# Carrying the last scans of one head into the next: a fused decoder's software pipeline, re-ordered at its seam

## The chip, the core and the metric

The kernel runs on one core of a Trainium2 chip. The metric is the device time of one launch in microseconds (us). The engines are TensorE (PE in the profile, PEld for its weight loads), VectorE (DVE), ScalarE (ACT), GpSimd (POOL) and SyncE (SP), which here only issues DMAs. Each engine works through its own list of instructions in order; semaphores are all that holds one against another.

## What is computed

A two-layer decoder with a norm behind each of its six sublayers, over 32 sequences of 256 tokens with 256 features, and 120 context tokens each, all in float32:

```
x = layernorm(x + random_features(x))              # norm 1
x = layernorm(x + cross_attention(x, ctx))         # norm 2, 16 heads
x = layernorm(x + cycles(x))                       # norm 3: 3 times x += coupling(x) * twist(x)
x = layernorm(x + mamba(x))                        # norm 4
x = layernorm(x + gated(x, ctx))                   # norm 5
x = layernorm(x + experts(x))                      # norm 6: 8 experts, the best one chosen
```

The mamba sublayer makes 512 channels out of 256 features, convolves them along the tokens (4 taps), and runs for each of 16 states a recurrence `h = a_t * h + b_t` over the tokens; the states are summed, multiplied by a gate and projected back.

```
xc = silu(conv(x_ssm) + conv_b);  delta = softplus(xc);  a = exp(delta * A)
h  = a_t * h + xc_t * xc_t        # 16 states for each channel
y  = xc * sum(h) * silu(res) + D * xc;   out = y @ W_out.T
```

## The kernel before

**Tiling.** The 32 sequences are taken in 16 groups of two (`G = 16`), which the code calls heads of the pipeline: 512 tokens, as four tiles of 128 (`NT`). The 512 mamba channels are four blocks of 128 (`IC`); one scan instruction runs one state of one block over all 512 tokens. A group's mamba so has 64 scans, and `PLAN` orders them with four output steps: output step c turns the summed states of block c into input for the out-projection, and is placed behind the fifth scan of the next block; the last is step 68, at the end.

**Pipeline.** One turn of the loop handles parts of four groups at once: `f` (its cross attention and the three cycles), `m` (its mamba), `b` (gated sublayer and experts) and `nxt` (random features, keys and values, first norm's sum). The next turn takes the group that was `f` as its `m`, and so on. Two turns lead in, thirteen are a hardware loop, one more follows, then `drain` (mamba of the last group beside the experts of the one before) and `last_turn`.

**Order.** The order of the work in each engine's list is written by hand: `turn` for PE, `turn_` for VectorE, ScalarE and GpSimd. `states(m, k)` on VectorE runs the plan up to step k; `decays(m, k)` on ScalarE makes the exponentials that the scans read, up to 12 scans ahead (`RING`), and ahead of each block the square of the convolved input, into a PSUM bank that the scans read (`SQUARE_AT` says before which exponential). GpSimd's `add_states` adds each scan's result to the block's sum, up to 6 scans behind (`HRING`), and multiplies by the gate.

In a turn, VectorE begins with the fourth norm of `b` (`ln4_sum`, `ln4_apply`), whose input is complete once PE has done the last quarter of the out-projection (`mamba_out(b, 3, 4)`). It goes on with the convolutions of `m` for the first two and the last two blocks (`convolve`) and the maxima of `f`'s attention scores (`maxima`; PE's `scores` work in three PSUM banks and wait for them). Then come the scans, with everything else between them: the experts' weighted sums (`combine`, 16 tiles in pairs; two banks, so that PE's `experts(k)` waits for the sum of tile k - 2), the rotations of the three cycles (`rotate`, two in each cycle, each behind four matmul layers with ScalarE's functions between), the first norm's sum of `nxt`. At the end stand all of the scans and output step 3, the third cycle's rotations, the third norm, the applies of the first, third and sixth norms.

On PE the third cycle (`cycle(f, 2 * NB)`) follows the last experts; then come three quarters of the out-projection and the transposes of the rotated rows (`rotate_back`). The next turn begins with `rotate_back` of the other half, the last quarter of the out-projection, the transposes of the first and third norms, and then in turns the in-projection of `m` (`mamba_in`, eight blocks j, four PSUM places) and the scores of `f`. ScalarE follows with the copies out of PSUM.

The first norm reads `x0` (the group's rows, loaded by SP) and writes `x12`, which the second and third norms use too; GpSimd's `add_bias` then adds a bias to it in `x12`. SP loads the next rows into `x0` when the first norm has been applied (`x_free`).

## Time and profile before

| | us |
|---|---|
| three runs | 3034.12, 3043.29, 3048.86 |
| median | 3043.29 |
| the profiled execution's own time | 3045.47 |
| its span, first to last instruction | 3043.7 |
| granted TensorE clock over the span | 0.871 |

| engine | busy us | share of the span |
|---|---|---|
| PE | 2534.7 | 83% |
| DVE | 2427.9 | 80% |
| ACT | 1783.1 | 59% |
| POOL | 1489.1 | 49% |

All times below come from that one profiled execution. A share is an average over stages in which different engines set the pace. "Idle before" in a row is the time that the engine stood still ahead of the group, and the name behind the arrow is what ended it.

### The profile page before, as it was taken

How to read it: one execution, taken by the hardware profiler on the slowest of the kernel's cores; microseconds unless marked ns; L12 is line 12 of the kernel's file. 1: busy time of each engine (PE TensorE's matmuls, PEld its weight loads, DVE VectorE, ACT ScalarE, POOL GpSimd, SP SyncE). 2: the span in 40 equal slices, each digit the busy share in tenths (PEclk: the TensorE clock that was granted, in tenths of full speed). 3: DMA queues.
4: the chain of work that ended last, by engine and by line, in shares of the span. 5: the costliest groups of instructions: out<-in, count | busy, mean ns of one | idle time of the engine just before them, and what ended most of it. 6: DMA issues, size and time to landing. Idle time of an engine off the chain costs nothing.

```text
span 3043.7 us, 41553 instructions
## 1 busy us (share of the span) xinstructions
PE 2534.7 (83%) x11020; PEld 1467.6 (48%) x11020; DVE 2427.9 (80%) x4128; ACT 1783.1 (59%) x3174; POOL 1489.1 (49%) x1159
## 2 busy tenths in 40 slices
PE   6986898979889787888979888897978989787566
PEld 3544454545445454445545444454545545454333
DVE  2257888897878889788888978788797888978794
ACT  1557574756647475665747566474665747566631
POOL 1036364555536365454646545354563645545470
PEclk7867899888989899898998979888898988988787
DMA  3000000000000000000000000000000000000000
GB/s 133 11 8 11 14 11 15 17 14 7 10 20 11 15 14 4 21 10 16 16 15 14 4 21 10 15 17 14 14 4 21 10 15 7 7 7 1 14 0 14
DMA packets 16837, 45.63 MB, mean 15 GB/s; under 512 B 2248, under 2 KB 7056, under 8 KB 16400
## 3 DMA queue, kind: packets, MB, share of 16 engines
q1 hardware_dynamic: 16656, 43.96, 4.3%
q14 instruction: 159, 1.30, 0.1%
q8 instruction: 22, 0.36, 0.0%
HBM read 35.57 MB, written 8.39 MB: 14 GB/s over the span
## 4 chain that ended last, share of the span: by engine, by line
PE 51%; DVE 23%; issue 14%; ACT 9%; DVEq 2%; ACTq 0%; POOL 0%; DMA 0%; SPq 0%; POOLq 0%
PE bank L535 49%; DVE h_ring L1094 10%; DVE x L1204 3%; DVE ln_stats L386 2%; ACT a_ring L1531 2%; DVE smax L1006 1%; ACT L1383 1%; PE bank L412 1%; DVE x L404 1%; DVE soft L1073 1%; ACT gate L1477 1%; ACT L1537 1%; DVE xpad L1100 1%; DVE ln_mv L390 1%; ACT spare L1467 1%
## 5 line engine op out<-in xcount | busy, mean ns | idle before, releaser
L1753 POOL TENSOR_TENSOR ysum<-ysum,h_ring 128x512 f32<-128x512 f32 x896 | 1155.2, 1289 | 538.2 <-DVE h_ring L1094 474.6
L1094 DVE TENSOR_TENSOR_SCAN h_ring<-a_ring,bank 128x512 f32<-128x512 f32 x1024 | 1171.3, 1198 | 49.9 <-ACT bank L1526 25.2
L1531 ACT ACTIVATE a_ring<-soft,decay 128x510 f32<-128x510 f32 x1024 | 669.5, 715 | 157.0 <-DVE h_ring L1094 156.6
L535 PE MATMUL bank<-w_expert_w,x45T 128*128 128x512 f32 x1024 | 527.4, 661 | 184.3 <-DVE x L1204 180.9
L535 PEld LDWEIGHTS bank<-w_expert_w,x45T 128*128 128x128 f32 x1024 | 208.2, 211 | 466.3 <-DVE x L1204 240.6
L1740 POOL TENSOR_TENSOR soft<-xc,soft 128x512 f32<-128x512 f32 x64 | 81.0, 1276 | 657.3 <-ACT soft L1509 657.3
L535 PE MATMUL bank<-x3T,w_winT 128*128 128x512 f32 x512 | 298.1, 719 | 41.0 <-ACT x3T L418 29.0
L1006 DVE TENSOR_REDUCE smax<-bank 128x4 f32<-128x480 f32 x256 | 156.2, 651 | 141.8 <-PE bank L535 141.8
L535 PE MATMUL bank<-qT,kmask 32*120 32x256 f32 x1024 | 212.4, 508 | 48.8 <-ACT spare L1430 39.8
L535 PE MATMUL bank<-spare,w_cn_w 128*128 128x256 f32 x768 | 218.3, 409 | 36.7 <-ACT spare L1463 22.5
L1204 DVE SCALAR_TENSOR_TENSOR x<-bank,weight,x 128x256 f32<-128x256 f32 x512 | 213.2, 472 | 23.4 <-PE bank L535 22.1
L397 ACT ACTIVATE ln_logv<-ln_mv,eps 128x4 f32<-128x4 f32 x96 | 28.3, 295 | 303.7 <-DVE ln_mv L390 232.9
L1753 POOL TENSOR_TENSOR ysum<-h_ring 128x512 f32<-128x512 f32 x64 | 81.5, 1273 | 253.9 <-DVE h_ring L1094 253.7
L535 PEld LDWEIGHTS bank<-x3T,w_winT 128*128 128x128 f32 x512 | 106.8, 225 | 170.4 <-issue 115.7
L535 PE MATMUL bank<-kmask,qT 32*128 32x240 f32 x1024 | 150.4, 414 | 46.0 <-DVE smax L1006 45.2
L1430 ACT ACTIVATE spare<-bank 120x512 f32<-120x512 f32 x256 | 138.4, 593 | 85.3 <-PE bank L535 85.1
L535 PEld LDWEIGHTS bank<-spare,w_cn_w 128*128 128x128 f32 x768 | 132.1, 193 | 105.8 <-ACT spare L1463 37.4
L535 PE MATMUL bank<-x12T,w_cn_w 128*128 128x256 f32 x768 | 180.1, 385 | 2.4 <-ACT x12T L1416 2.4
L412 PE MATMUL bank<-w_ident,x 128*128 128x128 f32 x640 | 128.4, 329 | 53.5 <-DVE x L404 49.6
L535 PEld LDWEIGHTS bank<-x12T,w_cn_w 128*128 128x128 f32 x768 | 146.1, 192 | 40.3 <-issue 20.1
L1463 ACT ACTIVATE spare<-bank,w_columns 128x256 f32<-128x256 f32 x192 | 80.4, 471 | 138.3 <-PE bank L535 138.0
L535 PEld LDWEIGHTS bank<-kmask,qT 32*128 32x128 f32 x1024 | 94.2, 197 | 129.3 <-DVE smax L1006 83.8
(146 smaller groups left out, 3877.2 us busy)
## 6 DMA issues: line engine op xcount, KB each, us to landing
x0T<-in_xT SPq DMA_DIRECT2D x16, 512.0 KB, 3.3
x<-in_x SPq DMA_DIRECT2D x16, 512.0 KB, 4.6
out<-x SPq DMA_DIRECT2D x16, 512.0 KB, 3.2
ctxT<-in_ctxT SPq DMA_DIRECT2D x16, 240.0 KB, 2.6
ctxTb<-in_ctxT SPq DMA_DIRECT2D x16, 240.0 KB, 2.6
ctxb<-in_ctx SPq DMA_DIRECT2D x16, 240.0 KB, 3.1
w_expert_w<-in_expert_w SPq DMA_DIRECT2D x1, 2048.0 KB
w_winT<-in_winT SPq DMA_DIRECT2D x1, 1024.0 KB
```

The lines of the kernel that those rows point to most:

```text
L386: n.chain.then(v.bn_stats(n.stats[:, t, :], n.sum[:, t, :]))
L390: last = v.bn_aggr(n.mv[:, t, :], n.stats[:, t, :])
L412: last = pe.transpose(banks[c][:, t * P:(t + 1) * P], n.x[:, t, c * P:(c + 1) * P], ident[:, :])
L535: return pe.matmul(o, l, r, start=start, stop=stop)
L1006: v.tensor_reduce(smax[:, t, :].rearrange("p (e r h) -> p r e h", e=DC, r=4)[:, r, :, :], bank[u % 3][:, 0:480].rearrange("p (e h k) -> p ...
L1094: scanned.then(v.tensor_tensor_scan(h_ring[:, k % HRING, :], a_ring[:, k % RING, :, :].rearrange("p b s -> p (b s)"), xc2, 0.0, ALU.mult, ...
L1204: v.scalar_tensor_tensor(out=acc[:, t, :], in0=banks[s % len(banks)][:, e * D:(e + 1) * D], scalar=weight[:, t, x:x + 1], in1=acc[:, t, :] ...
L1430: a.activation(probs[:, s % 4, :, :].rearrange("p k s -> p (k s)"), bank[s % 3][0:KEYS, :], ACT.Exp, scale=1.0 / np.sqrt(DK)).then_inc(pro ...
L1463: a.activation(h1[:, b, r, :], bank[b][:, r * S:(r + 1) * S], ACT.Gelu, bias=col("cn_b1", r)).then_inc(l1_ready.sem, 1)
L1531: a.activation(a_ring[:, k % RING, :, 1:S], delta[:, c, :].rearrange("p (b s) -> p b s", b=NB)[:, :, 1:S], ACT.Exp, scale=decay[:, k:k + 1 ...
L1740: p.tensor_tensor(out=delta[:, c, :], in0=xc[:, c, :], in1=soft[:, c, :], op=ALU.add)\
L1753: p.tensor_tensor(out=total, in0=first, in1=h_ring[:, k % HRING, :], op=ALU.add)\
```

## The change

- The plan's last seven steps (six scans and output step 3) of a group are no longer run at the end of its turn but at the head of the next (`CARRY = 6`): the six scans first, then the first convolution of the next group, then the output step. The remaining scans, expert sums and the first norm's sum are dealt out anew.
- PE's last quarter of the out-projection goes behind the first scores; the transposes of the fourth norm, some blocks of the in-projection and some scores change places. VectorE's fourth norm stands behind the output step and the first maxima; ScalarE's part of it stands behind the first silu and the fourth block's copy, and the softplus and the fourth norm's copies come right behind.
- The third cycle begins after experts 12 and 13; experts 14 and 15 stand behind its second and third layers. ScalarE does the last six exponentials behind the cycle, and the last block's square two exponentials earlier.
- The first norm is applied in place, in `x0`, half of it ahead of the third norm's sum; its transposes go tile by tile. GpSimd's bias add writes `x12` out of `x0`, and waits until the third norm's sum has read `x12`; SP waits for that add before it loads the next rows.
- The drain is ordered in the same way.

```diff
-SQUARE_AT = (0, 18, 36, 59)
+SQUARE_AT = (0, 18, 36, 57)
+CARRY = 6
...
-        n1, n2, n3 = Norm("ln1", x12, x12T, x0), ...
+        n1, n2, n3 = Norm("ln1", x0, x12T), ...
...
             def x_free(g):
-                sp.wait_ge(n1.x_ready.sem, n1.x_ready.at(g, NT))
+                sp.wait_ge(x1b_ready.sem, x1b_ready.at(g, 1))
...
+        def norm_turn_tiles(pe, n, g, banks):
+            for t in range(NT):
+                pe.wait_ge(n.x_ready.sem, n.x_ready.at(g, t + 1))
+                for c in range(DC):
+                    last = pe.transpose(banks[c][:, t * P:(t + 1) * P], n.x[:, t, c * P:(c + 1) * P], ident[:, :])
+                    if t == NT - 1:
+                        last.then_inc(n.turned.sem, 1)
...
# PE
-            def cycle(f, s):
+            def cycle(f, s, b=None):
...
+                    if b is not None and n in (2, 3):
+                        experts(b, 12 + n, 13 + n)
...
             def turn(f, m, b, nxt):
                 if m is not None:
                     rotate_back(m, 1)
-                if b is not None:
-                    mamba_out(b, IC - 1, IC)
                 if f is not None:
-                    norm_turn(pe, n1, f, TURN1)
+                    norm_turn_tiles(pe, n1, f, TURN1)
...
                     scores(f, 0, 1)
+                if b is not None:
+                    mamba_out(b, IC - 1, IC)
                 if m is not None:
                     mamba_in(m, b, 3, 4)
                 if f is not None:
                     scores(f, 1, 2)
+                if m is not None:
+                    mamba_in(m, b, 4, 5)
                 if b is not None:
                     pe.wait_ge(n4.x_ready.sem, n4.x_ready.at(b, NT))
                     norm_turn(pe, n4, b, MB)
-                if m is not None:
-                    mamba_in(m, b, 4, 5)
                 if f is not None:
                     scores(f, 2, 3)
+                if m is not None:
+                    mamba_in(m, b, 5, 6)
                 if b is not None:
                     gated_in(b)
                 if f is not None:
-                    scores(f, 3, 4)
-                if m is not None:
-                    mamba_in(m, b, 5, 6)
-                if f is not None:
-                    scores(f, 4, 5)
+                    scores(f, 3, 5)
...
                 if b is not None:
-                    experts(b, 12, 16)
+                    experts(b, 12, 14)
                 if f is not None:
-                    cycle(f, 2 * NB)
+                    cycle(f, 2 * NB, b)
...
# VectorE
             def turn_(f, m, b, nxt):
+                states(b, len(PLAN) - 1)
+                if m is not None:
+                    convolve(m, 0)
+                states(b, len(PLAN))
+                if f is not None:
+                    maxima(f, 0, 1)
                 if b is not None:
                     ln4_sum(b)
                     ln4_apply(b)
-                if m is not None:
-                    convolve(m, 0)
                 if f is not None:
-                    maxima(f, 0, 2)
+                    maxima(f, 1, 2)
...
                     combine(b, 8, 10)
+                states(m, 47)
+                if b is not None:
+                    combine(b, 10, 12)
                 states(m, 50)
-                if b is not None:
-                    combine(b, 10, 12)
-                states(m, 52)
                 if nxt is not None:
                     ln1_sum(nxt)
-                states(m, 54)
+                states(m, 52)
                 if b is not None:
                     combine(b, 12, 14)
-                states(m, len(PLAN) - 1)
+                states(m, 57)
                 if b is not None:
                     combine(b, 14, 16)
                     ln6_stats(b)
+                states(m, len(PLAN) - 1 - CARRY)
                 if f is not None:
                     rotate(f, 4)
                     rotate(f, 5)
-                states(m, len(PLAN))
+                if nxt is not None:
+                    norm_apply(v, n1, nxt, 0, 2)
                 if f is not None:
                     ln3_sum(f)
                 if nxt is not None:
-                    norm_apply(v, n1, nxt)
+                    norm_apply(v, n1, nxt, 2, NT)
...
# ScalarE
-                if b is not None:
-                    norm_rstd(a, n4, b)
                 if m is not None:
                     mamba_in(m, 0, 2)
                 if f is not None:
                     queries(f)
                 if m is not None:
-                    mamba_in(m, 2, IC)
-                if b is not None:
-                    norm_copy(a, n4, b, MB)
-                if m is not None:
+                    mamba_in(m, 2, 3)
                     silu()
                     silu_conv(m, 0, 2)
                     nat()
+                    mamba_in(m, 3, IC)
+                if b is not None:
+                    norm_rstd(a, n4, b)
+                if m is not None:
                     softplus(m, 0, 2)
+                if b is not None:
+                    norm_copy(a, n4, b, MB)
...
-                decays(m, STEPS)
+                decays(m, STEPS - CARRY)
                 if f is not None:
                     cycle(f, 2 * NB)
                     nat()
                 if nxt is not None:
                     norm_rstd(a, n1, nxt)
+                decays(m, STEPS)
...
# GpSimd
-            def add_bias(g):
+            def add_bias(g, m):
+                if m is not None:
+                    p.wait_ge(n3.sum_ready.sem, n3.sum_ready.at(m, 2))
```

## Rows read from the trace of the kernel before

**Rows 1.** The page's busy times (us, share, instructions) and one DMA issue (KB, us).

```profile
PE 2534.7 (83%) x11020; PEld 1467.6 (48%) x11020; DVE 2427.9 (80%) x4128; ACT 1783.1 (59%) x3174; POOL 1489.1 (49%) x1159
...
x<-in_x SPq DMA_DIRECT2D x16, 512.0 KB, 4.6
```

**Rows 2.** Stretches: from:to, length, busy us by engine, granted clock, DMA.

```profile
360.52:2692.69 2332.17, 2007.53 (x8945) 1165.16 (x8945) 1964.77 (x3329) 1444.03 (x2574) 1205.35 (x933) 0.90 0.04 13
...
1522.55:1574.24 51.69, 39.08 (x129) 24.01 (x128) 50.19 (x93) 23.36 (x40) 30.52 (x24) 0.89 0.00 1
1574.24:1610.90 36.66, 32.08 (x128) 16.90 (x127) 25.03 (x52) 21.71 (x35) 8.08 (x6) 0.92 0.08 29
...
1527.60:1533.00 5.40, 5.40 (x9) 2.36 (x10) 5.40 (x6) 3.73 (x6) 3.61 (x3) 0.68 0.00 0
```

**Rows 3.** DVE's timeline, tail: start, us, instruction, count, [idle before <- what ended it].

```profile
1527.86 6.76 DVE L1094 TENSOR_TENSOR_SCAN h_ring<-a_ring,bank 128x512 f32<-128x512 f32 x6
...
1562.67 0.66 DVE L1047 TENSOR_TENSOR qT<-couple,x12T 128x256 f32<-128x256 f32 x1
1563.25 1.48 DVE L1048 TENSOR_TENSOR qT<-couple,x12T 128x256 f32<-128x256 f32 x1
...
1566.91 0.75 DVE L1100 SCALAR_TENSOR_TENSOR xpad<-ysum,w_columns,xc 128x512 f32<-128x512 f32 x1
1568.55 1.29 DVE L379 TENSOR_TENSOR spare<-bank,x 128x512 f32<-128x512 f32 x2 [0.89 <-PE bank L719]
...
1574.15 1.38 DVE L1225 TENSOR_SCALAR x<-x,ln_mv,ln_rstd 128x256 f32<-128x256 f32 x4
```

**Rows 4.** DVE's timeline, head.

```profile
1578.52 1.90 DVE L1133 TENSOR_SCALAR x<-bank,ln_mv,ln_rstd 128x256 f32<-128x256 f32 x4 [0.61 <-ACT ln_rstd L399]
1582.47 0.88 DVE L1071 TENSOR_SCALAR soft<-xpad,w_columns 128x512 f32<-128x512 f32 x2 [2.05 <-ACT xpad L1489]
1583.27 4.06 DVE L1073 SCALAR_TENSOR_TENSOR soft<-xpad,w_columns,soft 128x512 f32<-128x512 f32 x6
...
1606.31 1.22 DVE L1006 TENSOR_REDUCE smax<-bank 128x4 f32<-128x480 f32 x2 [0.60 <-PE bank L535]
```

**Rows 5.** PE's timeline: experts 10 and 11, 12 and 13, third cycle, out-projection.

```profile
1527.60 5.40 PE L535 MATMUL bank<-w_expert_w,x45T 128*128 128x512 f32 x8 [3.76 <-DVE x L1204]
...
1536.29 3.60 PE L535 MATMUL bank<-w_expert_w,x45T 128*128 128x512 f32 x8
...
1550.56 3.62 PE L535 MATMUL bank<-x12T,w_cn_w 128*128 128x256 f32 x16
...
1568.79 1.89 PE L535 MATMUL bank<-w_woutT,xpad 128*128 128x256 f32 x8
```

**Rows 6.** ACT's timeline: the third cycle's last coupling, the softplus.

```profile
1559.55 0.60 ACT L1482 ACTIVATE couple<-gate,base,gate_scale 128x256 f32<-128x256 f32 x1
...
1596.56 1.15 ACT L1506 ACTIVATE soft<-xc 128x512 f32<-128x512 f32 x2
```

**Rows 7.** A stretch of the drain; two lines' durations (min/median/max ns, first and last start).

```profile
2965.57 8.30 POOL L1753 TENSOR_TENSOR ysum<-ysum,h_ring 128x512 f32<-128x512 f32 x6
...
2970.35 5.01 DVE L1225 TENSOR_SCALAR x<-x,ln_mv,ln_rstd 128x256 f32<-128x256 f32 x4
...
L1073 DVE SCALAR_TENSOR_TENSOR soft<-xpad,w_columns,soft x192: 740/745/749, 166.4 to 2853.9; 128x512 f32<-128x512 f32 x192
...
L1753 POOL TENSOR_TENSOR ysum<-ysum,h_ring x896: 1261/1270/1730, 201.3 to 2972.6; 128x512 f32<-128x512 f32 x180
```

**Rows 8.** POOL's timeline over tail and head.

```profile
1529.23 8.02 POOL L1753 TENSOR_TENSOR ysum<-ysum,h_ring 128x512 f32<-128x512 f32 x6 [5.73 <-DVE h_ring L1094]
...
1563.13 1.33 POOL L1758 TENSOR_TENSOR ysum<-ysum,res 128x512 f32<-128x512 f32 x1
1598.31 2.49 POOL L1740 TENSOR_TENSOR soft<-xc,soft 128x512 f32<-128x512 f32 x2 [33.85 <-ACT soft L1509]
...
1605.19 1.27 POOL L1729 TENSOR_TENSOR sqsum<-feats 128x512 f32<-128x512 f32 x1
```

More of the change, by code:

```diff
@@ L399, in norm_rstd, with norm_apply @@
             a.activation(n.rstd[:, :], n.logv[:, :], ACT.Exp, scale=-0.5).then_inc(n.rstd_ready.sem, 1)
-        def norm_apply(v, n, g):
+        def norm_apply(v, n, g, t0=0, t1=NT):
             v.wait_ge(n.rstd_ready.sem, n.rstd_ready.at(g, 1))
-            for t in range(NT):
+            for t in range(t0, t1):
                 v.tensor_scalar(n.x[:, t, :], n.sum[:, t, :], n.mv[:, t, 0:1], n.rstd[:, t:t + 1],
@@ L924, in turn @@
                 if b is not None:
-                    experts(b, 12, 16)
+                    experts(b, 12, 14)
                 if f is not None:
-                    cycle(f, 2 * NB)
+                    cycle(f, 2 * NB, b)
+                elif b is not None:
+                    experts(b, 14, 16)
                 if m is not None:
@@ L1110, in states @@
                     scanned.start(v, g)
+                scanned.g = g
                 while scanned.n < upto:
@@ L1296, in turn_ @@
                     combine(b, 8, 10)
-                states(m, 50)
+                states(m, 47)
                 if b is not None:
                     combine(b, 10, 12)
-                states(m, 52)
+                states(m, 50)
                 if nxt is not None:
                     ln1_sum(nxt)
-                states(m, 54)
+                states(m, 52)
                 if b is not None:
                     combine(b, 12, 14)
-                states(m, len(PLAN) - 1)
+                states(m, 57)
                 if b is not None:
@@ L1325, in drain @@
             def drain(m, b):
+                states(b, len(PLAN) - 1)
+                convolve(m, 0)
+                states(b, len(PLAN))
                 ln4_sum(b)
                 ln4_apply(b)
-                convolve(m, 0)
                 convolve(m, 2)
@@ L1573, in turn_ @@
                 if m is not None:
-                    mamba_in(m, 2, IC)
+                    mamba_in(m, 2, 3)
+                    silu()
+                    silu_conv(m, 0, 2)
+                    nat()
+                    mamba_in(m, 3, IC)
+                if b is not None:
+                    norm_rstd(a, n4, b)
+                if m is not None:
+                    softplus(m, 0, 2)
                 if b is not None:
@@ L1577, in turn_ @@
                 if m is not None:
-                    silu()
-                    silu_conv(m, 0, 2)
-                    nat()
-                    softplus(m, 0, 2)
                     decays(m, 6)
@@ L1655, in turn_ @@
                     norm_rstd(a, n1, nxt)
+                decays(m, STEPS)
+                if b is not None:
+                    norm_rstd(a, n6, b)
                 if f is not None:
                     norm_rstd(a, n3, f)
-                if b is not None:
-                    norm_rstd(a, n6, b)
             def drain(m, b):
                 norm_copy(a, n3, m, TURN)
-                norm_rstd(a, n4, b)
-                mamba_in(m, 0, IC)
-                norm_copy(a, n4, b, MB)
+                mamba_in(m, 0, 3)
                 silu()
@@ L1669, in drain @@
                 nat()
+                mamba_in(m, 3, IC)
+                norm_rstd(a, n4, b)
                 softplus(m, 0, 2)
+                norm_copy(a, n4, b, MB)
                 decays(m, 12)
@@ L1686, in drain @@
                 copy_weights(b)
-                decays(m, 60)
+                decays(m, 58)
                 norm_rstd(a, n6, b)
@@ L1763, in turn_ @@
                 if f is not None:
-                    add_bias(f)
+                    add_bias(f, m)
                 if nxt is not None:
```

2 lines of the change are left out of this document (1 added, 1 removed).

## The prediction

> **What bounds it now.** I read the share of each engine first [rows 1]: TensorE (PE) and VectorE (DVE) are both busy some eight tenths, so neither share decides, and the stages have to be taken apart. The stretches do that [rows 2]. From the first scan of one mamba head to that of the next takes 179.4 us on average (2332.17 / 13). I cut out of one turn two neighbouring stretches that the change touches. The tail, from the second cycle's first rotation to the end of the third norm's apply (1522.55 to 1574.24), has DVE busy 50.19 of 51.69 us: DVE sets its end. The head, from there to the next head's first scan (1574.24 to 1610.90), has DVE busy only 25.03 of 36.66 us and PE 32.08: there DVE mostly waits for PE. The third stretch, back to the rotation, holds no edited step. On DVE each stretch begins where the one before ends, so the turn changes by what tail and head change.
>
> The DVE timeline of the tail [rows 3] shows what fills it: scans back to back, six in 6.76 us, between the experts' sums. Only 0.89 us before the third norm's sum is a wait. The head's timeline [rows 4] shows one norm's apply, two convolutions and sixteen maxima, with waits between.
>
> **The tail, part by part.** Six scans go out of it: 6.7 us, as the six of 1527.86 up to the next instruction. The output step goes out: 0.7. The first norm, now written in place, no longer waits until the third norm has read its residual, so two of its tiles stand in the 0.89 us wait: 0.9. Together 8.3 us [rows 3].
>
> Against that stands one new wait. The sum of experts 10 and 11 now comes after three scans, at about 1531.2, but their matmuls begin at 1527.60, when an earlier sum has freed the banks, and end at 1533.0 [rows 5]; the second tile is late, by 1.4 us. What is behind it on DVE, the scans and the rotations, waits too. Gain: 8.3 - 1.4 = 6.9 us, so the third apply ends near 1567.3.
>
> Two things must stay hidden for this. The third cycle is put among the last experts: on PE it can begin when experts 12 and 13 end, at 1539.9 [rows 5]. Before, it lasted 9.6 us from its first matmul, 1550.56, to its last coupling on ScalarE (ACT), 1560.15 [rows 5, 6]; two experts inside add at most 2 x 1.8. That is 1553.1, and the rotations are wanted at 1562.67 - 6.7 + 1.4 = 1557.4 [rows 3]. The cover is 4.3 us, and each microsecond beyond it would cost one. ACT has the last chunk's square and its exponential ahead of the cycle, and that square waits for scan 47, now at about 1537.7. ACT is free for the cycle a square, an exponential and a table change later, about when its first matmuls end (1541.7); what it is later comes off the cover. Loading x waits for POOL's bias add instead of DVE's apply. Its transfer lands 4.6 us after issue [rows 1], and its reader stands at the end of the turn; queued behind it on SP is only a load that waits for the fifth norm anyway. No DMA is added. That is nothing, and if the cover went it would be those 4.6 us.
>
> **The head, part by part.** I count from the end of the third apply. The last norm's apply: 1.3 [rows 3]. Six scans: 6.7, to 8.0; PE has by then filled the first two blocks. Convolution of two blocks: 0.88 + 4.06, about 4.9 [rows 4], to 12.9. Output step 0.7, to 13.6. Now PE, with this out step ahead of it in its queue, does eight matmuls of 1.9 us [rows 5] and the fourth block of the in-projection, as long; ACT, whose wait for the convolution now stands ahead of it, copies it (0.6, half of its pair of 1.15 on the same shape [rows 6]) and makes the fourth norm's factor (0.6, the wait before 1578.52 [rows 4]): 5.1 with a hop between each, to 18.7. DVE fits two maxima and the norm's statistics in and then waits; the next maxima stand behind that wait. Apply 1.9, two maxima 1.2, the second convolution 4.9: 26.7. Then the six pairs of maxima that are left: a pair with its score matmuls is 1.82 apart (0.60 + 1.22 [rows 4]), five steps make 9.1, a block of the in-projection in between 1.0, the last pair 1.2, and 0.8 until the first scan: 12.1. So 38.8 us against 36.66: the head gives 2.1 back, and a turn would still gain 4.8.
>
> **What the port takes.** This sum leaves one thing out. POOL adds the states, and while it works, some DVE instructions stretch. At 2970.35 four apply instructions that take 1.38 us elsewhere took 5.01: POOL ran add upon add (2965.57), and one of them got through for each add [rows 3, 7]. In the tail a rotation's multiply took 1.48 us while POOL's multiply of 1563.13 ran [rows 3, 8]. Scans, whose second input is in PSUM, keep their time beside the adds (1527.86 against 1529.23 [rows 3, 8]). The convolution reads two tensors from SBUF, as the rotation does. All 192 of its accumulating instructions took 740 to 749 ns [rows 7], because POOL is idle then: its adds end at 1564.46 and it begins again at 1598.31, behind both convolutions [rows 8]. The change ends this twice.
>
> The first convolution now follows six scans at once. POOL's six adds are 1.34 us apart (8.02 / 6) and the multiply is 1.33 [rows 8]; they begin one scan late and end about 3.8 us after the last scan. In that time three convolution instructions get through, and five of 0.67 follow: 7.9 instead of 4.9, so +3.0. The second convolution now comes 3.1 us (apply and maxima) after the fourth norm's factor. ACT goes from this factor straight to the softplus, a pair of 1.15 and half of a second like it [rows 6], so POOL's two deltas, bias add and squares, six instructions in 8.15 us (1598.31 to 1606.46 [rows 8]), begin 1.8 us after it, and 6.8 us of them are left. Five convolution instructions get through, and two of them hold POOL itself by some 0.45 each (its longest add is 1730 ns against 1270 [rows 7]). Then three are left: 6.8 + 0.9 + 0.6 + 2.0 = 10.3 instead of 4.9, so +5.4.
>
> No row shows a held convolution; the bounds are 0 and 8.4 us, and I take 8.4, because rotation and apply, the nearest rows, were held in full. The Trainium skill, page "SBUF — State Buffer", section "Who interferes with whom", has VectorE and GpSimd share a port pair that one holds for a whole instruction, and names VectorE instructions with two SBUF inputs among those that need it. By that rule the convolutions are held; without it a turn would gain 4.8 us.
>
> **The sum.** Head 38.8 + 8.4 = 47.2, so +10.5; tail -6.9; a turn +3.6 us. Fifteen turns hand six scans on, the last into the drain, whose order is the same and which I count alike. 15 x 3.6 = 54 us on the profiled execution's 3045.47: 3099 us. That execution is 2 us above the median of the runs. I leave two terms of about 1 us out against each other. This turn's 178.49 us are 0.9 below the mean, mostly by a short head. And PE's clock: PE waits about 4 us for the output step and 6 us for the second convolution's maxima. After a wait of 3.76 us the eight matmuls of 1527.60 took 5.40 us, at a granted clock of 0.68, that is mostly at the lower level of 1.2 GHz, against 3.60 for the like eight of 1536.29 [rows 2, 5]; two such drops are 0 to 3.6 us.
>
> **The rivals.** *Faster: the scans fall into DVE's waits.* If POOL's work slips past the convolutions, or VectorE gets the port first, a turn gains 4.8: 3045 - 72 = 2973 us; with the first hold alone, 3.0, it gains 1.8: 3018. It decides from holds under 4.8 us in all. For it speaks that DVE is idle 11.6 us in the head; against it, that both overlaps follow from the written order. The Trainium skill, page "Perfetto Trace Analysis", section "Optimization Strategy", has interleaving of regimes with different busiest engines pay; this rival is what that would give. Chance 0.2.
>
> *No change.* Holds of about 4 to 6 us cancel the gain: 3045. Chance 0.12.
>
> *Much slower: the clock.* Both new PE waits bring the lower level, +3.6 more: 15 x 7.2 = 108, 3153 us. For it speaks the row of 1527.60; against, that DVE, not PE, sets most of the new head. Chance 0.15.
>
> My forecast, 3099, holds 0.53, with 3060 to 3135 as its own range. For 8 in 10 I take 3005 to 3150: it cuts the full gain and the worst of the clock. About 0.5%, some 15 us, is what a measurement of this kernel can tell from no change. Faster by more: 0.2; within: 0.12; slower: 0.68.
>
> **What would show it.** In the changed kernel's trace: a tail of about 45 us; accumulating convolution instructions with a maximum of 1.4 to 2.9 us instead of 749 ns; DVE's first convolution beginning while POOL still adds; POOL's deltas beginning before the second convolution; a head near 47 us with PE waits before the last out-projection and before the fourth score group. Should the convolution's maximum stay under 0.8 us, the port step is wrong and the kernel is faster. Should the rotations wait for the coupling, the cover was too thin, and the tail gains less.

## The result, and the profile after

The changed kernel is slower: 3190.4 us median (3183.51 to 3199.26, four runs) against 3043.29, a ratio of 1.0507, 95% interval 1.0478 to 1.0537. The forecast was slower, at 3099 us with 3150 as the upper end; the time lies 40 us beyond that end. The profiled execution took 3186.54 us, 141 more than the one of before.

The page's busy times, and four stretches (from:to, length, busy us by engine, granted clock, DMA): thirteen turns, the tail and the head of one turn, and a part of that head.

```profile
PE 2604.2 (82%) x11020; PEld 1518.9 (48%) x11020; DVE 2576.6 (81%) x4128; ACT 1769.8 (56%) x3174; POOL 1506.6 (47%) x1159
```

```profile
373.43:2837.25 2463.82, 2077.03 (x8943) 1214.26 (x8944) 2097.03 (x3329) 1432.51 (x2574) 1219.66 (x933) 0.86 0.04 12
1407.81:1453.93 46.12, 35.59 (x122) 22.80 (x121) 44.03 (x86) 22.58 (x40) 21.60 (x17) 0.90 0.00 1
1453.93:1506.47 52.54, 39.95 (x134) 20.81 (x133) 40.09 (x59) 21.77 (x36) 18.19 (x13) 0.80 0.05 20
1488.88:1499.12 10.24, 6.57 (x19) 3.52 (x20) 5.88 (x10) 2.35 (x4) 0.00 (x0) 0.50 0.00 0
```

A turn takes 189.5 us (2463.82 / 13) against 179.4 [rows 2]. The tail is shorter, 46.12 us against 51.69, and the head longer, 52.54 against 36.66. The granted clock over that head is 0.80 (0.92 before), and in the last stretch 0.50, the lower of the two levels, 1.2 GHz.

DVE's timeline in this tail and head (start, us, instruction, count, [idle before <- what ended it]):

```profile
1418.39 1.27 DVE L1217 SCALAR_TENSOR_TENSOR x<-bank,weight,x 128x256 f32<-128x256 f32 x3 [1.47 <-PE bank L545]
...
1443.39 1.16 DVE L1059 TENSOR_TENSOR qT<-couple,x12T 128x256 f32<-128x256 f32 x1
1444.47 1.48 DVE L1060 TENSOR_TENSOR qT<-couple,x12T 128x256 f32<-128x256 f32 x1
...
1455.86 6.78 DVE L1106 TENSOR_TENSOR_SCAN h_ring<-a_ring,bank 128x512 f32<-128x512 f32 x6 [0.64 <-issue]
1463.62 1.95 DVE L1083 TENSOR_SCALAR soft<-xpad,w_columns 128x512 f32<-128x512 f32 x2 [0.99 <-ACT xpad L1510]
1465.49 5.07 DVE L1085 SCALAR_TENSOR_TENSOR soft<-xpad,w_columns,soft 128x512 f32<-128x512 f32 x6
...
1480.71 3.93 DVE L1083 TENSOR_SCALAR soft<-xpad,w_columns 128x512 f32<-128x512 f32 x2
1484.56 6.63 DVE L1085 SCALAR_TENSOR_TENSOR soft<-xpad,w_columns,soft 128x512 f32<-128x512 f32 x6
1491.11 1.21 DVE L1018 TENSOR_REDUCE smax<-bank 128x4 f32<-128x480 f32 x2
1493.81 1.22 DVE L1018 TENSOR_REDUCE smax<-bank 128x4 f32<-128x480 f32 x2 [1.49 <-PE bank L545]
...
1500.77 1.22 DVE L1018 TENSOR_REDUCE smax<-bank 128x4 f32<-128x480 f32 x2 [3.03 <-PE bank L545]
```

The two convolutions (L1083 and L1085 together) took 6.9 and 10.5 us where they took 4.9 [rows 4]. POOL's timeline shows what ran beside them: the carried scans' adds and the gate's multiply beside the first; the deltas, the bias add and the squares beside the second.

```profile
1457.24 8.04 POOL L1780 TENSOR_TENSOR ysum<-ysum,h_ring 128x512 f32<-128x512 f32 x6 [11.57 <-DVE h_ring L1106]
1465.36 1.33 POOL L1785 TENSOR_TENSOR ysum<-ysum,res 128x512 f32<-128x512 f32 x1
1479.37 2.50 POOL L1767 TENSOR_TENSOR soft<-xc,soft 128x512 f32<-128x512 f32 x2 [12.67 <-ACT soft L1530]
1481.83 2.53 POOL L1761 TENSOR_TENSOR x<-x,w_rows 128x1024 f32<-128x1024 f32 x1
1484.32 2.67 POOL L1751 TENSOR_TENSOR feats<-x0T 128x512 f32<-128x512 f32 x2
1487.06 1.59 POOL L1754 TENSOR_TENSOR sqsum<-feats 128x512 f32<-128x512 f32 x1
```

PE's timeline of the same head, from the last out-projection on:

```profile
1471.28 3.29 PE L545 MATMUL bank<-w_woutT,xpad 128*128 128x256 f32 x8 [2.15 <-DVE xpad L1112]
1474.35 2.32 PE L545 MATMUL bank<-x3T,w_winT 128*128 128x512 f32 x4
...
1491.81 1.97 PE L545 MATMUL bank<-kmask,qT 32*128 32x240 f32 x8 [6.02 <-DVE smax L1018]
1494.52 1.97 PE L545 MATMUL bank<-kmask,qT 32*128 32x240 f32 x8 [0.74 <-DVE smax L1018]
1496.42 3.31 PE L545 MATMUL bank<-x3T,w_winT 128*128 128x512 f32 x4
1499.66 1.08 PE L545 MATMUL bank<-kmask,qT 32*128 32x240 f32 x8
```

PE waits 2.15 us for the output step and then needs 3.29 us for the out-projection that took 1.89 [rows 5]. It waits 6.02 us for the maxima behind the second convolution, and then a pair of scores takes 1.97 us instead of 1.08: the pairs of maxima come 2.7 us apart instead of 1.82. Where the clock is back, at 1499.66, the scores take 1.08 again.

### The profile page after: what moved, and what is told of

The parts are those of the page before. It is cut to its first block, busy times and chain, and to the rows that moved or that the text cites. A ratio compares the mean times of both kernels' runs of the same rounds, so it can differ in the third digit from the quotient of the medians.

```text
span 3184.7 us, 41484 instructions
## 1 busy us (share of the span) xinstructions
PE 2604.2 (82%) x11020; PEld 1518.9 (48%) x11020; DVE 2576.6 (81%) x4128; ACT 1769.8 (56%) x3174; POOL 1506.6 (47%) x1159
## 2 busy tenths in 40 slices
DMA packets 16837, 45.63 MB, mean 14 GB/s; under 512 B 2248, under 2 KB 7056, under 8 KB 16400
## 4 chain that ended last, share of the span: by engine, by line
PE 50%; DVE 24%; issue 15%; ACT 10%; DVEq 1%; ACTq 0%; DMA 0%; POOL 0%; SPq 0%; POOLq 0%
PE bank L545 49%; DVE h_ring L1106 7%; DVE x L1217 2%; DVE soft L1085 2%; DVE smax L1018 2%; ACT a_ring L1552 2%; ACT L1404 2%; DVE x L405 1%; DVE ln_stats L387 1%; DVE qT L1060 1%; DVE soft L1083 1%; ACT gate L1498 1%; DVE qT L1059 1%; DVE x L1146 1%; PE bank L413 1%
## 5 line engine op out<-in xcount | busy, mean ns | idle before, releaser
L1552 ACT ACTIVATE a_ring<-soft,decay 128x510 f32<-128x510 f32 x1024 | 661.2, 714 | 59.7 <-DVE h_ring L1106 59.5
L545 PE MATMUL bank<-w_expert_w,x45T 128*128 128x512 f32 x1024 | 499.9, 630 | 108.0 <-DVE x L1217 104.6
L545 PEld LDWEIGHTS bank<-w_expert_w,x45T 128*128 128x128 f32 x1024 | 199.6, 201 | 354.1 <-issue 195.6
L545 PE MATMUL bank<-x3T,w_winT 128*128 128x512 f32 x512 | 326.9, 779 | 30.4 <-ACT x3T L428 23.8
L545 PE MATMUL bank<-kmask,qT 32*128 32x240 f32 x1024 | 179.1, 478 | 130.1 <-DVE smax L1018 128.0
L545 PEld LDWEIGHTS bank<-kmask,qT 32*128 32x128 f32 x1024 | 110.9, 232 | 216.0 <-DVE smax L1018 146.3
L545 PEld LDWEIGHTS bank<-x3T,w_winT 128*128 128x128 f32 x512 | 120.5, 251 | 179.7 <-issue 136.0
L545 PE MATMUL bank<-w_woutT,xpad 128*128 128x256 f32 x512 | 142.4, 440 | 52.0 <-DVE xpad L1112 52.0
L1085 DVE SCALAR_TENSOR_TENSOR soft<-xpad,w_columns,soft 128x512 f32<-128x512 f32 x192 | 184.2, 1023 | 0.0
```

What stands on the lines that cost most here:

```text
L545: return pe.matmul(o, l, r, start=start, stop=stop)
L1085: step = v.scalar_tensor_tensor(out=o, in0=x, scalar=w, in1=o, op0=ALU.mult, op1=ALU.add)
L1552: a.activation(a_ring[:, k % RING, :, 1:S], delta[:, c, :].rearrange("p (b s) -> p b s", b=NB)[:, :, 1:S], ACT.Exp, scale=decay[:, k:k + 1 ...
```

## The experiments

Theory: a turn's loss is the two holds of the convolutions by POOL, and on top of them TensorE's lower clock behind the waits that the new order and the holds make for PE. Rivals: the carried scans themselves cost what they bring; or PE's clock is a bystander.

For every run I measured tail and head as the prediction cuts them, and averaged them over the twelve pairs of tail and head that lie wholly in the loop, so these means differ a little from the single turn of [rows 2]. "Second convolution" gives when it begins, counted from the head's start, and how long it lasts; "low clock" is the part of the head in which the granted clock was 0.50. Ratios are to the kernel before, run on the same chip, with 95% intervals.

| kernel | tail | head | second convolution | low clock | turn | median us | ratio |
|---|---|---|---|---|---|---|---|
| before | 52.10 | 37.69 | 19.17, 4.85 | 9.1 | 179.42 | 3043.29 | |
| after | 45.85 | 54.10 | 27.54, 10.48 | 25.5 | 189.75 | 3190.4 | 1.0507 |
| 1 POOL behind the convolution | 46.51 | 46.07 | 27.29, 4.85 | 15.9 | 182.08 | 3083.82 | 1.0111 (1.0077 to 1.0145) |
| 2 twelve fills | 48.08 | 51.18 | 25.04, 10.49 | 10.8 | 188.80 | 3173.49 | 1.0423 (1.0376 to 1.0469) |
| 3 nothing carried | 62.55 | 48.97 | 22.77, 10.48 | 19.7 | 201.39 | 3364.57 | 1.1029 (1.0991 to 1.1067) |
| 4 both 1 and 2 | 48.28 | 46.63 | 25.41, 4.85 | 4.6 | 184.27 | 3116.54 | 1.0230 (1.0193 to 1.0267) |
| 5 1 and three fills | 46.12 | 44.12 | 25.56, 4.85 | 8.7 | 179.70 | 3061.56 | 1.0069 (1.0037 to 1.0100) |
| 6 block in the wait | 46.56 | 41.96 | 23.70, 4.85 | 10.6 | 179.16 | 3018.65 | 0.9937 (0.9906 to 0.9967) |
| 7 only the fourth norm later | 51.24 | 48.00 | 22.40, 10.48 | 16.6 | 188.00 | 3196.75 | 1.0525 (1.0485 to 1.0565) |
| 8 before, with the hold | 52.24 | 47.37 | 18.98, 10.55 | 20.2 | 189.60 | 3185.73 | 1.0477 (1.0436 to 1.0517) |
| 9 7 with POOL behind | 51.26 | 41.31 | 22.48, 4.85 | 10.6 | 181.46 | 3107.24 | 1.0196 (1.0140 to 1.0252) |
| 10 6, taps apart | 45.63 | 43.68 | 23.59, 12.23 | 11.5 | 183.16 | 3096.80 | 1.0146 (1.0112 to 1.0179) |
| 11 before, taps apart | 51.83 | 37.80 | 18.36, 11.01 | 8.2 | 182.16 | 3085.81 | 1.0116 (1.0082 to 1.0149) |
| 12 10, nothing carried | 51.12 | 43.13 | 22.47, 12.24 | 12.4 | 187.75 | 3172.31 | 1.0396 (1.0362 to 1.0429) |

In 10 to 12 the second convolution's time includes the maxima between its taps.

### 1. POOL's work behind the second convolution

```diff
             def turn_(f, m, nxt):      # GpSimd
                 if m is not None:
+                    p.wait_ge(conv_ready.sem, conv_ready.at(m, IC))
                     deltas(m, 0, 2)
```

> The changed kernel, with POOL's two deltas, its bias add and its squares let go only behind the second convolution. Theory (that convolution is held by POOL's instructions, and the long PE wait behind it brings the lower clock): the convolution falls from 10.5 to 4.9 us, which is 5.6 us a turn, and the 15.3 us from its end to the next first scan fall to about 12.1 at the full clock; 8.8 us a turn over 15 turns, 3060 us. If only the hold is a cost and the clock stays low: 3106. Rival (the second convolution's length lies beside other work, or the deltas are wanted sooner): 3190 or more.

Measured 3083.82 us, between the theory's two numbers. The convolution is back at 4.85 us in every turn. POOL's first delta now ends its wait on DVE's last tap:

```profile
1619.62 2.49 POOL L1767 TENSOR_TENSOR soft<-xc,soft 128x512 f32<-128x512 f32 x2 [19.04 <-DVE soft L1085]
```

The head falls by 8.0 us: 5.6 are the hold, 2.4 came with it, as the low clock went from 25.5 to 15.9 us of the head. So this hold costs 8.0 us of the head with what comes with it, and something besides it remains.

### 2. Further matmuls in PE's waits

```diff
+            def fill(b, to, k):
+                if b is not None:
+                    for _ in range(k):
+                        mm(bank[to][:, :], ident[:, :], expert_w[:, 0, 0:2 * D], True, True)
...
+                fill(b, 5, 2)                      # ahead of rotate_back(f, 0)
...
+                    fill(b, 5, 2)                  # in norm_turn_tiles(n1), ahead of tile 2
...
+                    fill(b, 2, 1)                  # ahead of mamba_in(m, b, 0, 2)
...
+                    fill(b, 2, 2)                  # ahead of mamba_out(b, IC - 1, IC)
...
+                    pe.wait_ge(smax_ready.sem, smax_ready.at(f, 4))
+                    fill(b, 0, 5)                  # ahead of scores(f, 3, 5)
```

> The changed kernel, with twelve further matmuls of 512 columns a turn, whose results nobody reads, put into PE's new waits: two ahead of the last rotations' transposes, two inside the first norm's transposes, one ahead of the in-projection, two ahead of the last out-projection, five ahead of the fourth score group. Theory (the 5 to 8 us that the head is longer than the sum of its steps come from TensorE's lower clock behind these waits): PE stays at the full clock, the head falls from 52.5 to 55.3 us to about 48, 5 to 7 us a turn, 3085 to 3115 us, with both convolutions held as before. Rival (the head is set by DVE's and POOL's work and PE's clock is a bystander): 3190 or, with more PE work, slower.

Measured 3173.49 us: the expected time was missed. The fills that stand in the tail lengthened it by 2.2 us, and in ten of the twelve heads the clock fell again behind the second convolution, in two of these only briefly (heads of 49.3 us). But two heads kept it from there to their end (47.8 and 48.0 us), and that allows the cleanest comparison of the study: two turns of one execution, the same instructions in the same order. One such head and one of the others as stretches:

```profile
887.00:935.04 48.04, 42.35 (x159) 21.38 (x157) 40.77 (x59) 21.84 (x36) 18.21 (x13) 0.97 0.06 23
1452.16:1504.90 52.74, 46.42 (x158) 23.64 (x157) 40.95 (x58) 21.70 (x35) 18.71 (x13) 0.86 0.06 21
```

And PE's timeline behind the second convolution, first in the one, then in the other:

```profile
925.30 1.08 PE L547 MATMUL bank<-kmask,qT 32*128 32x240 f32 x8 [0.74 <-DVE smax L1031]
926.31 1.98 PE L547 MATMUL bank<-x3T,w_winT 128*128 128x512 f32 x4
928.22 1.08 PE L547 MATMUL bank<-kmask,qT 32*128 32x240 f32 x8
...
1490.03 1.75 PE L547 MATMUL bank<-kmask,qT 32*128 32x240 f32 x8 [0.74 <-DVE smax L1031]
1491.71 3.78 PE L547 MATMUL bank<-x3T,w_winT 128*128 128x512 f32 x4
1495.42 1.97 PE L547 MATMUL bank<-kmask,qT 32*128 32x240 f32 x8
```

At a clock of 0.97 the head takes 48.04 us, at 0.86 it takes 52.74: 4.7 us of clock, with the holds the same in both. So a head with both holds and nearly the full clock takes 48.0, where the prediction put 47.2.

### 3. Nothing carried

```diff
-CARRY = 6
+CARRY = 0
...
-                decays(m, STEPS)      # ScalarE, behind the cycle: all are done ahead of it now
```

> The changed kernel with none of the six scans carried into the next head; the output step there, the third cycle among the experts, the later fourth norm and the first norm in place stay. Theory (holds and clock): the tail gets its 6.7 us back, the head loses them and the first convolution's hold of 2.1 us, while the second convolution's hold of 5.6 us and the low clock stay: about 2 us a turn less, 3160 us. Rival (the six carried scans are what costs): within 30 us of the kernel before, 3043.

Measured 3364.57 us: both expectations missed. The head says what was asked: with no scan in it, it still takes 49.0 us, 11 more than before. The tail shows a circle that I had not seen. ScalarE's exponentials run at most 12 scans ahead, and with all of them ahead of the cycle, the cycle's functions wait for late scans; experts 14 and 15 stand behind the cycle's layers on PE, and DVE's next scans behind the experts' sums. PE's and DVE's timelines:

```profile
1705.92 3.78 PE L545 MATMUL bank<-spare,w_cn_w 128*128 128x256 f32 x8 [6.65 <-ACT spare L1484]
```

```profile
1712.13 0.48 DVE L1217 SCALAR_TENSOR_TENSOR x<-bank,weight,x 128x256 f32<-128x256 f32 x1 [5.83 <-PE bank L545]
...
1729.01 1.20 DVE L1059 TENSOR_TENSOR qT<-couple,x12T 128x256 f32<-128x256 f32 x1
```

So the third cycle among the experts needs the carry; the two cannot be judged apart in this way, and run 7 takes both out.

### 4. Runs 1 and 2 together

> Both edits of the first two runs at once: POOL's deltas, bias add and squares behind the second convolution, and the twelve further matmuls. Theory: the hold of 5.6 us and the low clock's 5 to 7 us go together, some 12 us a turn, 3010 us, faster than the kernel before. Rival (both take away the same time, since the clock falls only behind the wait that the hold makes): no faster than the first of the two alone, 3060.

Measured 3116.54 us, slower than run 1 alone, as the rival has it. But the reason is not the rival's. With the second convolution at 4.85 us, the five fills ahead of the fourth scores had no wait to lie in: behind that convolution the head takes 16.4 us (46.63 - 25.41 - 4.85), against 13.9 in run 1. The low clock is down to 4.6 us, and the second convolution begins 1.9 us earlier than in run 1. The five fills spoil this run as a test of either theory; run 5 leaves them out.

### 5. Run 1 and the three fills ahead of the second convolution

> The changed kernel with POOL's work behind the second convolution, as in the first run, and of the further matmuls only the three ahead of that convolution: one ahead of the in-projection, two ahead of the last out-projection. (In the run with all twelve, the five ahead of the fourth scores had no wait left to fall into, since the convolution's hold was gone.) Theory (the clock term is real): the out-projection and the block behind it run at the full clock, the second convolution begins 25.0 us into the head as in the runs with fills, the head is about 42 us against 45 to 47, and the time is 3035 to 3050 us. Rival (the clock is a bystander): no faster than 3084.

Measured 3061.56 us, 12 above the expected range. In a turn that keeps its clock the head is 41.99 us, and in one that does not 46.07:

```profile
857.24:899.23 41.99, 36.57 (x140) 18.72 (x139) 35.31 (x59) 21.78 (x36) 17.56 (x13) 0.96 0.07 26
1388.20:1434.27 46.07, 39.97 (x139) 20.82 (x139) 35.32 (x60) 21.64 (x35) 17.57 (x13) 0.87 0.06 23
```

The first is 24.97 us to the second convolution, 4.85 for it and 12.18 from there to the first scan. The prediction's working has 24.8 and 12.1. Five heads of the twelve are below 43 us; the others are 2.5 to 4.4 us longer than the first. Against the kernel before on the same chip, run 1 stood at 1.0111 and this one stands at 1.0069, some 13 us less, by three matmuls a turn whose results nobody reads; the two intervals overlap, and the two heads shown, of one execution, are the stronger evidence against the bystander.

### 6. Useful work in PE's wait

```diff
-                if b is not None:
-                    mamba_out(b, IC - 1, IC)
                 if m is not None:
                     mamba_in(m, b, 3, 4)
+                if b is not None:
+                    mamba_out(b, IC - 1, IC)
                 if f is not None:
                     scores(f, 1, 2)
...
                 if b is not None:                 # VectorE
                     ln4_sum(b)
-                    ln4_apply(b)
                 if f is not None:
                     maxima(f, 1, 2)
+                if b is not None:
+                    ln4_apply(b)
...
+                    a.wait_ge(n4.sub_ready.sem, n4.sub_ready.at(b, 2))   # ScalarE, ahead of mamba_in(m, 3, IC)
```

and the edit of run 1.

> The changed kernel with POOL's work behind the second convolution and useful work in PE's wait: the in-projection's fourth block goes ahead of the last out-projection on PE, the second scores go right behind it, their maxima between the fourth norm's statistics and its apply, and ACT's copy of the fourth block waits for the out-projection, whose input it overwrites. Theory (the wait for the output step costs a block, an apply chain and the clock): the head falls to 40 to 42 us, the tail stays at 46, a turn is about 176 us, and the time 2990 to 3030 us, under the kernel before. Rival (the order matters little once the hold is gone): 3070 to 3090.

Measured 3018.65 us, in the expected range: the only kernel of the study that is faster than the one before, by a small 0.6% (interval 0.3% to 0.9%). Its profiled execution was its slowest, 3043.99 us, and the table's means are from that one. The block now lies in the wait, of which 0.32 us is left in this turn of PE's timeline:

```profile
1760.05 1.98 PE L545 MATMUL bank<-x3T,w_winT 128*128 128x512 f32 x4
1762.35 1.99 PE L545 MATMUL bank<-w_woutT,xpad 128*128 128x256 f32 x8 [0.32 <-DVE xpad L1112]
```

### 7. Only the fourth norm later

```diff
-CARRY = 6
+CARRY = 0
...
-                    experts(b, 12, 14)
+                    experts(b, 12, 16)
                 if f is not None:
-                    cycle(f, 2 * NB, b)
+                    cycle(f, 2 * NB)
```

and the sums of the tail on VectorE in the order of before.

> The changed kernel with nothing carried, the third cycle behind the experts again and the tail's sums in the order of before; the output step in the head, the later fourth norm and the first norm in place stay. Theory (what costs is that the fourth norm's later place puts the second convolution beside POOL's work and PE before waits): with no scans in it the head is still 48 to 50 us against 37 before, and the tail about 51: 11 us a turn more, 3190 to 3220 us. Rival (the six carried scans are what costs, by their own time and their hold on the first convolution): within 30 us of 3043.

Measured 3196.75 us, as the theory had it, and the same as the full change. The tail is 51.2 us, the head 48.0. So what this run keeps is enough for the whole loss: the output step in the head, the later place of the fourth norm with the order of PE and ScalarE that goes with it, and the first norm in place. The second convolution lies beside POOL's deltas here (10.48 us) and not in run 9 (4.85), so the hold is one part of that loss; the steps that are kept were not run one by one. The carry and the third cycle's move together take 5.4 us out of the tail, put 6.1 into the head, and so neither caused the loss nor made up for any of it.

### 8. The hold in the kernel before

```diff
             def turn_(f, m, nxt):      # GpSimd, in the kernel before
+                if f is not None and m is not None:
+                    p.wait_ge(smax_ready.sem, smax_ready.at(f, 4))
+                    for k in range(6):
+                        p.tensor_tensor(out=h_ring[:, k, :], in0=expert_w[:, 0, 0:T], in1=expert_w[:, 0, 0:T],
+                                        op=ALU.add)
                 if m is not None:
                     deltas(m, 0, 2)
```

> The kernel before with six further adds of 512 columns on POOL, whose results nobody reads, let go by the second pair of maxima, that is together with the second convolution. They measure the hold by itself. Theory: one convolution instruction gets through for each POOL add, the convolution goes from 4.9 to about 10.4 us, and the head grows by that 5.6 us and by up to 3 more where PE, waiting for the maxima behind it, falls to the lower clock: 3130 to 3175 us. Rival (the hold is an accident of the changed order, or its time lies beside PE's work): 3045 to 3060.

Measured 3185.73 us, 11 above the expected range. DVE's, POOL's and PE's timelines of one head:

```profile
1861.23 1.66 DVE L1071 TENSOR_SCALAR soft<-xpad,w_columns 128x512 f32<-128x512 f32 x2
1862.81 8.97 DVE L1073 SCALAR_TENSOR_TENSOR soft<-xpad,w_columns,soft 128x512 f32<-128x512 f32 x6
```

```profile
1861.39 8.18 POOL L1764 TENSOR_TENSOR h_ring<-w_expert_w 128x512 f32<-128x512 f32 x6 [27.76 <-DVE smax L1006]
```

```profile
1872.41 1.97 PE L535 MATMUL bank<-kmask,qT 32*128 32x240 f32 x8 [6.67 <-DVE smax L1006]
```

Nothing else of the kernel is changed, and 8.18 us of POOL's adds, with the first delta right behind them, beside one convolution cost 9.7 us of head (47.37 against 37.69): the convolution grows by 5.7, and the rest comes with the clock, which is low for 20.2 us of the head instead of 9.1. In the head shown all of DVE's waits behind that convolution end on PE's scores. The hold, with what it does to PE behind it, is enough by itself to make a loss as large as that of the change.

### 9. Run 7 with POOL's work behind the second convolution

The edit of run 1 on the kernel of run 7.

> The run with only the fourth norm later (nothing carried, third cycle behind the experts) with POOL's work behind the second convolution. Theory: the hold of 5.6 us and about 3 us of low clock behind it go, the head falls from 47.9 to about 39.3 us with the tail at 51.1, a turn is about 179 us: 3040 to 3075 us, level with the kernel before and no slower than the first run, 3084, which carries the six scans. Then the carry by itself is worth nothing: what the tail saves is spent in the head. Rival (the carry is worth the 5 us by which the tail is shorter): 3084 plus 75, about 3160 us.

Measured 3107.24 us (3085.82 to 3121.27): neither the theory's range nor the rival's number. In the profiled executions, 3085.82 here and 3088.66 in run 1, tail and head make 92.57 us here and 92.58 there: the carry, with the third cycle's place, takes 4.75 us out of the tail and puts 4.76 into the head. Up to the second convolution DVE stands idle for 9.6 us here and 5.2 there, so the six scans do fill 4.4 us of its waits; the hold on the first convolution (7.41 us in run 1, 4.86 here) takes 2.5 of that back. Two of the four runs were some 30 us longer, at a granted clock of 0.852 and 0.853 against 0.860 and 0.862. Whether the carry is worth nothing or the 23 us between the two medians at this stage stays open.

### 10, 11 and 12. The second convolution's taps apart

```diff
-                    convolve(m, 2)
-                    maxima(f, 2, 8)
+                    convolve(m, 2, lambda k: maxima(f, k + 1, k + 2))   # called ahead of taps 1 to 3
+                    maxima(f, 5, 8)
```

on the kernel of run 6 (run 10), on the kernel before with the edit of run 1 (run 11), and on the kernel of run 7 with the edits of run 6 (run 12).

> The run with the fourth block in PE's wait, and in it the second convolution's taps taken apart: three pairs of maxima go between its four taps, so that DVE convolves while PE makes the next scores. Theory: from the second convolution's start to the next first scan DVE has 4.9 + 6 x 1.22 us of work and PE about 15, against 18.6 us now; the head falls by 2 to 4 us, and the time to 2960 to 2995 us. Rival (PE's blocks set that stretch, or POOL's deltas, released later, do): within 15 us of 3019.

> The kernel before with the same two edits that need nothing of the change: POOL's work behind the second convolution, and three pairs of maxima between its taps. Theory: its head is set by PE more than the changed one's (DVE is busy 25 of 36.7 us), so the head falls by 0 to 3 us: 3000 to 3045 us. If it falls as far as the run above, the change itself is worth nothing even when mended.

> The run above with all mends (POOL's work late, the fourth block in PE's wait, the taps taken apart) on the kernel in which nothing is carried and the third cycle stands behind the experts. Theory (carry and third cycle give the tail 5 us and cost the head nearly as much, by six scans where DVE would wait for PE less than that, and a hold of 2 to 3 us on the first convolution): within 30 us of the mended kernel with the carry. Rival (the carry fills DVE's waits once the rest is mended): 60 to 80 us slower than it.

Measured 3096.80, 3085.81 and 3172.31 us; all three of the theories' ranges missed. Run 10 shows the mechanism that its rival names, but at a ratio of 1.0146 against 0.9937 it is some 2% slower than run 6, where the rival put it within 15 us. POOL's deltas wait for the last tap, which now comes 7 us later, and ScalarE, in order, waits for the first delta with the copies that PE needs behind it. ScalarE's and PE's timelines in run 10:

```profile
1633.43 0.60 ACT L1554 ACTIVATE bank<-xc 128x512 f32<-128x512 f32 x1 [11.68 <-POOL soft L1778]
```

```profile
1640.91 3.78 PE L545 MATMUL bank<-x3T,w_winT 128*128 128x512 f32 x4 [4.79 <-ACT res L1520]
```

The stretch behind the first scan grows by 3.2 us with it (93.84 us against 90.64 in run 6), and by 2.9 in run 11 (92.53 against 89.62 before). The taps apart are worth nothing while the deltas wait for them.

Run 12 against run 10 is the other side of run 9: the kernel without the carry is 75 us slower, as the rival had it. Tail and head make 94.25 us there and 89.31 here: the carry, again with the third cycle's place, takes 5.5 us out of the tail and puts only 0.55 into the head. Once PE's fourth block stands ahead of the out-projection, the second convolution begins 1.1 us later with the carried scans than without (23.59 and 22.47), not 4.8 (27.29 and 22.48 in runs 1 and 9): up to there DVE stands idle for 9.7 us in run 12 and 1.7 in run 10, so the scans fill 8.0 us in which DVE would have waited for PE's blocks and ScalarE's copies of them.

## Why the prediction missed

**The tail held.** Predicted 6.9 us shorter; by the means 6.25 (52.10 to 45.85). The stall at experts 10 and 11 is there, 1.47 us for 1.4. The cover of the third cycle held: in the turn shown ScalarE's last coupling starts at 1437.01, and the rotations begin at 1443.39. What I did not count are POOL's adds beside them: the first rotation's two multiplies took 1.16 and 1.48 us, where one of the two had been held before [rows 3]. ScalarE's row and POOL's:

```profile
1437.01 0.60 ACT L1503 ACTIVATE couple<-gate,base,gate_scale 128x256 f32<-128x256 f32 x1
...
1440.31 5.36 POOL L1780 TENSOR_TENSOR ysum<-ysum,h_ring 128x512 f32<-128x512 f32 x4 [3.39 <-DVE h_ring L1106]
```

**The holds held.** Predicted 7.9 and 10.3 us for the two convolutions; by the means 7.27 and 10.48. The terms that the prediction names for the first, 3.8 us and five instructions of 0.67, make 7.2 and not 7.9. Run 1 took the second away and run 8 made it in a kernel that had none. So semaphores are not all that holds one engine against another here. The rule cited from the Trainium skill, "SBUF — State Buffer", section "Who interferes with whom", agrees with these rows, and also in a point that I had left aside: it lists tensor_scalar among what can take the shared ports, and the convolution's first tap, a tensor_scalar with one tensor input, took 3.93 us for two where it took 0.88 [rows 4].

**The clock did not.** The step that failed is the one in which PE's clock, put at "0 to 3.6 us", was left out of the sum against a 0.9 us difference of the turn shown. It cost 6.7 us. By the means the head is 54.10 us, 6.9 above the 47.2 of the sum: 2.7 before the second convolution (27.54 for the 24.8 that its end at 26.7, less 4.9, and the first hold of 3.0 make), 0.2 in it, and 4.0 behind it (16.08 for 12.1). Runs 2 and 5 show what these parts take at the full clock: 25.0 us to the convolution and 12.2 behind it. So of the 10.3 us by which a turn is longer, 6.7 are the head's excess at the low clock (2.7 and 4.0), 3.5 the sum of the other steps (9.7 more in the head, which is 54.10 - 6.7 - 37.69, and 6.25 less in the tail), where the prediction had 3.6, and 0.2 lie in the stretch between. That 3.5 and 3.6 come so close is in part luck: the head of the one turn that the prediction took apart, 36.66 us, is 1.0 below the mean, and against the mean its own terms make 2.6 (9.5 more in the head, 6.9 less in the tail). Thirteen such turns make 134 of the 141 us.

The reason for leaving it out was wrong too. Against the clock stood "that DVE, not PE, sets most of the new head". That is so for the scans and the first convolution. From the output step on DVE waits for PE's out-projection, and behind the second convolution DVE and PE wait for each other in turn, five groups of scores and two blocks on PE, so each matmul at half the clock lengthens the head; and the wait that makes it, 6.02 us, follows from the hold that I had put into the sum. The bound of 3.6 us came from the excess of eight matmuls behind one wait (5.40 against 3.60 [rows 5]), taken twice. The waits themselves were no longer than foreseen, 2.5 and 6.0 us by the means for about 4 and 6. But more work than eight matmuls ran at the lower clock behind them. Of the 25.5 us of low clock in the head, 7.1 lie in its first 12 us (6.2 before), 5.1 from there to the second convolution (none before) and 13.2 from its start on (2.9 before). The rival "Much slower: the clock", 3153 us, has the right mechanism and is short by the same bound, and the range's upper end hung on it.

**The rivals.** A gain from scans that fall into DVE's waits came out neither here nor between runs 1 and 9, but it did between runs 10 and 12, after PE's order was mended. That the holds would only cancel the gain fell with their size: at 8.0 us together (2.4 and 5.6) they are more than the tail gives.

**Open.** Why the clock stays up in one turn and falls in another of the same instructions (runs 2 and 5) was not settled, nor what the carry is worth between runs 1 and 9, nor what run 6, the fastest kernel, would take without it: run 12 lacks the carry, but has the taps apart too, and those cost some 2% in run 10.

## What to carry to other kernels

A hold has two prices: its own length, and what the engine that waits behind it does next; here six unread adds on POOL beside one convolution cost 9.7 us for 5.7. When a step is moved later, look first at which of its neighbours now runs beside POOL, and let POOL's work go behind it, but not so late that ScalarE's queue stands. Where a new wait for PE cannot be avoided, put a block of useful work into it: the two together turned a loss of 5.1% into a gain of 0.6%.

## What the runs showed of the hardware

- DVE and POOL alternate, one instruction each: in run 8 six POOL adds and the first delta beside a convolution of eight instructions stretched it from 4.85 to 10.55 us, while POOL's adds took 1.21 to 1.48 us each.
- A tensor_scalar with one SBUF tensor was held like an instruction with two: 0.88 us for two [rows 4] became 3.93 beside POOL's work.
- The same four matmuls of an in-projection block took 1.98 us at the full clock and 3.78 at the lower, and a fill of about 4.5 us of matmuls in a wait of 6 us did not keep the clock up reliably: in the two turns shown of run 2 the wait left over was 1.77 and 1.76 us, and the clock fell in one of them only.
